# Four fused cross-attention layers on 8 cores: first loads split and reordered, rows broadcast later, slot sequences and merges replaced

**Profile.** One profiled execution on the slowest core, in us unless ns is written; L12 is line 12 of the kernel. 1 busy time (PEld: TensorE's weight loads), 2 busy tenths in 40 slices (PEclk: granted clock), 3 DMA queues, 4 the chain that ended last, 5 costly groups with the idle time before them and its releaser, 6 DMA issues.

```text
span 314.1 us, 4378 instructions; the slowest of 8 cores (306.4 to 314.1 us)
## 1 busy us (share of the span) xinstructions
PE 261.7 (83%) x1632; PEld 187.1 (60%) x1632; DVE 169.8 (54%) x351; ACT 143.9 (46%) x304; POOL 46.8 (15%) x83
## 2 busy tenths in 40 slices
PE   0159988879998989899783688999989997999993
PEld 0157555567764354557553355598778885788763
DVE  4015994339760457886614357772081665387504
ACT  1474667655213455696521237844103422556530
POOL 3310300211000303010101100020021041225402
PEclk9999999999999999999977759999999999799998
DMA  6599200000227277565007310000000000000001
GB/s 129 181 342 293 124 1 2 0 1 2 63 67 80 89 69 96 97 136 239 0 33 169 53 14 0 2 0 2 0 3 0 0 2 0 0 2 1 2 0 67
DMA packets 47310, 18.53 MB, mean 59 GB/s; under 512 B 41722, under 2 KB 45754, under 8 KB 46010
## 3 DMA queue, kind: packets, MB, share of 16 engines
q1 hardware_dynamic: 46858, 17.21, 22.8%
q10 hardware_dynamic: 432, 1.06, 1.6%
HBM read 15.15 MB, written 3.11 MB: 58 GB/s over the span
## 4 chain that ended last, share of the span: by engine, by line
PE 56%; DVE 15%; ACT 10%; DMA 8%; POOL 4%; issue 3%; SPq 3%; POOLq 0%; DVEq 0%; ACTq 0%
PE PA L889 18%; PE PD L889 13%; PE PA L1067 6%; DVE NM L752 4%; DMA XN<-scratch 3%; PE PD L1037 3%; DVE PB L756 3%; DMA CX<-ctx 3%; PE PD L1043 2%; SPq L428 2%; PE PD L1029 2%; POOL RSTD L482 2%; DMA scratch<-WIDE 2%; PE PA L1075 2%; PE PD L1056 2%
## 5 line engine op out<-in xcount | busy, mean ns | idle before, releaser
L752 DVE TENSOR_REDUCE NM<-PD 128x4 f32<-128x480 f32 (+2 forms) x72 | 44.7, 661 | 42.9 <-PE PD L1043 16.1
L643 ACT ACTIVATE PB<-PB 128x480 f32<-128x480 f32 (+1 forms) x68 | 40.3, 612 | 14.3 <-DVE PB L756 14.2
L660 ACT ACTIVATE PT<-PA 120x512 f32<-120x512 f32 (+1 forms) x56 | 31.9, 597 | 27.4 <-PE PA L1067 27.4
L756 DVE TENSOR_TENSOR PB<-PD,NM 128x480 f32<-128x480 f32 (+1 forms) x68 | 41.9, 658 | 0.0
L1067 PE MATMUL PA<-ID,PB 128*120 128x128 f32 (+1 forms) x272 | 40.1, 286 | 2.1 <-ACT PB L643 1.2
L1067 PEld LDWEIGHTS PA<-ID,PB 128*120 128x120 f32 (+1 forms) x272 | 31.2, 143 | 17.0 <-issue 7.6
L889 PE MATMUL PA<-XT,W 128*128 128x256 f32 x144 | 35.4, 400 | 0.7 <-ACT XT L579 0.7
L889 PEld LDWEIGHTS PA<-XT,W 128*128 128x128 f32 x144 | 28.1, 201 | 6.0 <-issue 1.0
L889 PE MATMUL PD<-W,WIDE 128*128 128x256 f32 x128 | 28.7, 381 | 1.2 <-ACT WIDE L636 0.7
L889 PEld LDWEIGHTS PD<-W,WIDE 128*128 128x128 f32 x128 | 23.9, 190 | 5.1 <-ACT WIDE L636 1.1
L889 PE MATMUL PA<-W,XT 128*128 128x256 f32 (+1 forms) x64 | 22.2, 495 | 1.0 <-ACT XT L579 0.5
(11 more groups left out here) (147 smaller groups left out, 390.7 us busy)
## 6 DMA issues: line engine op xcount, KB each, us to landing
W<-wall SPq DMA_DIRECT2D x9, 1024.0 KB, 13.5
scratch<-WIDE SPq DMA_DIRECT2D x8, 256.0 KB, 3.5
W<-wall ACTq DMA_DIRECT2D x2, 512.0 KB, 9.4
ROW<-rows SPq DMA_DIRECT2D x1, 1024.0 KB, 16.5
X<-x SPq DMA_DIRECT2D x2, 256.0 KB, 9.3
OT<-scratch SPq DMA_DIRECT2D x4, 128.0 KB, 4.1
XN<-scratch SPq DMA_DIRECT2D x4, 128.0 KB, 5.6
VS<-scratch SPq DMA_DIRECT2D x4, 128.0 KB, 5.7
```

The lines of the kernel that those rows point to most:

```text
L643: act.activation(p, p, ACT.Exp).then_inc(exp_done[s], 1)
L660: act.activation(dst, b.rearrange("p (h n) -> p h n", h=4), ACT.Copy).then_inc(a_empty[s], 1)
L752: done = own_later(dve.tensor_reduce(NM[s][:, (2 * i + e) % RING, 0:nh], tiles[e], AX.X, ALU.max, negate=True))
L756: dve.tensor_tensor(probs(s, blk, 2 * i + e)[:, 0:nh * n].rearrange("p (h n) -> p h n", h=nh), tiles[e], NM[s][:, (2 * i + e) % RING, 0:nh ...
```

**Old kernel.**

| | before |
|---|---|
| time, 3 runs | median 314.4 us (314.04 to 315.75) |
| the profiled execution | 316.22 us |
| span of its slowest core (core 6) | 314.1 us |
| spans of the 8 cores | 306.4 to 314.1 us |
| granted TensorE clock, by core | 0.958 (core 6) to 0.985 |
| TensorE busy | 261.7 us (83%) |
| VectorE busy | 169.8 us (54%) |
| ScalarE busy | 143.9 us (46%) |
| GpSimd busy | 46.8 us (15%) |

**Computes.**

```python
# L0: 16 heads of 16
q = rmsnorm(x, g_q) @ Wq;  c = rmsnorm(ctx, g_c);  k, v = c @ Wk, c @ Wv
x = rmsnorm(x + softmax(q k^T / 4, masked) v @ Wo, g_out)
# L1: token t sees context rows idx[t]-1 .. idx[t]+1
q = rmsnorm(x, gamma_q) @ Wq.T;  k, v = rmsnorm(ctx, gamma_kv) @ Wk.T, ... @ Wv.T
w = relu(q k^T / 4)**2 on those rows;  x = x + (w / max(sum w, 1e-6)) v @ Wo.T
# L2: q, k, v are reshaped (tokens, 256) -> (16, tokens, 16) without a transpose
x = ln(x + causal_attention(x @ w_qkv.T) @ w_sa_out.T)              # stage S
y = ln(x + attention(x @ wq.T, ctx @ wk.T, ctx @ wv.T) @ w_ca_out.T) # stage C
x = ln(y + relu(y @ w_ff1.T + b_ff1) @ w_ff2.T + b_ff2)             # stage F
# L3: 16 heads of 64, keys and values from ctx
x = layernorm(x + softmax(q k^T / 8) v @ W_O)                       # stage 3
```

**Patch.** The contexts of both slots are issued ahead of both x. ScalarE's queue loads the first weights in four parts of 256 KB (`k0`, `q0`, `v0`, `o0`) with a semaphore each, instead of two of 512 KB; the four parts cover the same block. The broadcast of the rows is issued after the weights of stage S, not after those of L1. All of both slots' sequences and all five merges are replaced. The scratch of the last layer norm's variance has a column of its own for each half. The work done is the same. Of the sequences only the lines of the start, of the passage from S to C and of stage F are shown here, and of the merges SyncE's and TensorE's.

```diff
 FOLLOWS = {"F1": "0", "F2": "1", "Q3": "V3", "O3": "S"}
 READERS = {"0": [("OUT", "0", 0)], "1": [("OUT", "1", 0)], "S": [("OUT", "S", 0)], "V3": [("v3", "3", 0), ("v3", "3", 1)]}
-WEIGHTS_OF = {"k": "kv0", "v": "kv0", "v3": "V3", "k3": "K3", "q3": "Q3", "OUT3": "O3", "f1": "F1", "f2": "F2"}
+WEIGHTS_OF = {"k": "k0", "q": "q0", "v": "v0", "v3": "V3", "k3": "K3", "q3": "Q3", "OUT3": "O3", "f1": "F1", "f2": "F2"}
...
@@ -85,38 +85,38 @@
 ORDER = [
-    "cnorm.0.0 cscale.0.0 masks.0.0 xnorm.0.0 xscale.0.0 cT.0.0 xT.0.0 k.0.0 q.0.0 v.0.0 km.0.0 S.0.0 "
...
-    "ckT.C.0 E.S.10 T.S.9 E.S.11 T.S.10 km.C.1 T.S.11 PV.S.1 OTT.S.1 ONT.S.0 OUT.S.0 ln.S.0 scale.S.0 "
-    "xT.C.0 qc.C.0 qout.C.0 qin.C.0 qpT.C.0 km.C.0 S.C.0 M.C.0 S.C.1 E.C.0 E.C.1 T.C.0 M.C.1 T.C.1 S.C.2 "
...
-    "cnorm.0.0 cscale.0.0 xnorm.0.0 xscale.0.0 cT.0.0 xT.0.0 q.0.0 k.0.0 masks.0.0 km.0.0 v.0.0 S.0.0 "
...
-    "M.S.5 load.F1.0 E.S.9 T.S.8 T.S.9 E.S.10 E.S.11 T.S.10 T.S.11 PV.S.1 OTT.S.1 ONT.S.0 OUT.S.0 ln.S.0 "
-    "scale.S.0 xT.C.0 ckT.C.0 qc.C.0 load.O3.0 km.C.0 qout.C.0 qin.C.0 qpT.C.0 S.C.0 M.C.0 km.C.1 E.C.0 "
...
-    "M.C.3 E.C.6 T.C.5 E.C.7 OTT.C.0 T.C.6 T.C.7 PV.C.1 OTT.C.1 ONT.C.0 OUT.C.0 ln.C.0 scale.C.0 k3.3.0 "
-    "k3.3.1 xT.F.0 f1.F.0 f1.F.1 f1.F.2 f1.F.3 f2.F.0 f2.F.1 ln.F.0 scale.F.0 xT.3.0 q3.3.0 q3.3.1 S.3.0 "
...
+    "cnorm.0.0 cscale.0.0 cT.0.0 xnorm.0.0 masks.0.0 k.0.0 km.0.1 km.0.0 xscale.0.0 xT.0.0 q.0.0 S.0.0 "
...
+    "ckT.C.0 T.S.9 E.S.10 E.S.11 T.S.10 T.S.11 PV.S.1 OTT.S.1 ONT.S.0 OUT.S.0 ln.S.0 scale.S.0 km.C.0 "
+    "xT.C.0 qc.C.0 qout.C.0 qin.C.0 qpT.C.0 S.C.0 M.C.0 S.C.1 E.C.0 M.C.1 E.C.1 T.C.0 E.C.2 E.C.3 T.C.1 "
...
+    "cnorm.0.0 cscale.0.0 cT.0.0 xnorm.0.0 k.0.0 km.0.1 xscale.0.0 km.0.0 masks.0.0 xT.0.0 q.0.0 S.0.0 "
...
+    "E.S.9 load.Q3.0 M.S.5 T.S.8 T.S.9 E.S.10 E.S.11 T.S.10 T.S.11 PV.S.1 OTT.S.1 ONT.S.0 OUT.S.0 ln.S.0 "
+    "scale.S.0 xT.C.0 ckT.C.0 km.C.0 qc.C.0 qout.C.0 qin.C.0 qpT.C.0 km.C.1 S.C.0 S.C.1 M.C.0 E.C.0 M.C.1 "
...
+    "k3.3.0 f1.F.0 f1.F.1 f1.F.2 f1.F.3 f2.F.0 f2.F.1 ln.F.0 scale.F.0 k3.3.1 xT.3.0 q3.3.0 q3.3.1 S.3.0 "
...
@@ -143,28 +143,28 @@
 
 TURNS = {
     "sp": [
-        0, 56, 71, 13, 5, 43, 52, 20, 89, 86, 1, 4,
+        0, 52, 68, 15, 2, 4, 18, 41, 40, 27, 86, 82, 4, 1,
...
     "pe": [
-        0, 5, 8, 1, 4, 2, 1, 3, 7, 1, 6, 6, 3, 3, 3, 4, 6, 1, 1, 4, 1, 4, 1, 1, 1, 3, 5, 3, 1, 1, 4, 5, 2, 2, 3, 1,
-        1, 1, 2, 1, 1, 1, 1, 2, 1, 3, 2, 2, 5, 3, 2, 1, 2, 1, 1, 1, 4, 4, 1, 1, 8, 3, 4, 1, 3, 2, 5, 2, 4, 7, 1, 7,
-        7, 4, 2, 2, 2, 1, 2, 1, 1, 4, 1, 3, 1, 7, 1, 5, 3, 1, 1, 6, 3, 1, 16, 6, 4, 7, 5, 1, 2, 6, 1, 1, 1, 3, 1, 4,
-        1, 2, 3, 2, 2, 1, 1, 1, 3, 1, 2, 5, 3, 1, 2, 1, 1, 1, 7, 2, 1, 2, 15, 5, 2, 2, 3, 1, 1, 6, 2, 2, 2, 7, 1, 8,
-        2, 13, 5, 3,
+        6, 3, 4, 2, 1, 5, 1, 2, 1, 4, 6, 3, 1, 1, 6, 1, 1, 3, 5, 4, 1, 1, 1, 1, 4, 1, 1, 4, 2, 3, 1, 2, 4, 2, 2, 1,
+        2, 4, 2, 2, 5, 1, 3, 3, 2, 1, 1, 2, 1, 2, 2, 2, 3, 2, 2, 1, 3, 2, 1, 1, 2, 4, 7, 3, 3, 1, 4, 1, 6, 2, 6, 7,
+        2, 1, 2, 7, 5, 4, 4, 2, 1, 3, 1, 2, 1, 4, 1, 8, 1, 5, 4, 1, 1, 6, 3, 2, 13, 3, 1, 2, 2, 7, 6, 2, 5, 1, 1, 2,
+        1, 3, 1, 2, 4, 7, 2, 2, 1, 1, 1, 1, 1, 1, 1, 1, 2, 6, 3, 1, 2, 1, 1, 1, 2, 1, 5, 4, 1, 2, 8, 1, 3, 4, 3, 1,
+        2, 1, 1, 2, 1, 2, 4, 4, 1, 4, 2, 6, 1, 9, 4, 4, 3, 4,
@@ -292,7 +292,7 @@
         PD = [stack.enter_context(nc.psum_tensor(f"PD{s}", [P, DEPTH, 512], F32)) for s in range(2)]
 
 
-        weights_in = {n: sem(f"weights_in_{n}") for n in [blk for blk, _ in BLOCK_WIDTHS] + ["kv0", *FOLLOWS]}
+        weights_in = {n: sem(f"weights_in_{n}") for n in [blk for blk, _ in BLOCK_WIDTHS] + ["k0", "q0", "v0", *FOLLOWS]}
@@ -371,6 +371,7 @@
 
             for s in range(B):
                 sp.dma_start(CX[s][:, :], ctx[s]).then_inc(ctx_loaded[s], 16)
+            for s in range(B):
                 sp.dma_start(X[s][:, :, :], x[s].rearrange("(t p) c -> p t c", p=P)).then_inc(x_loaded[s], 16)
             for s in range(B):
                 sp.dma_start(MCOL[s][:, :], mask[s:s + 1, :].rearrange("a n -> n a")).then_inc(marks_loaded[s], 16)
@@ -381,7 +382,7 @@
             for blk, width in BLOCK_WIDTHS[1:]:
                 sp.dma_start(W[:, at:at + width], wall[:, at:at + width]).then_inc(weights_in[blk], 16)
                 at += width
-                if blk == "1":
+                if blk == "S":
                     sp.dma_start(ROW[:, :, :], rows.rearrange("(a r) c -> a r c", a=1).to_broadcast([P, len(ROWS), D]))\
                       .then_inc(rows_in, 16)
 
@@ -472,14 +473,14 @@
             gp.wait_ge(consts, 5)
             sums = [0]
 
-            def rstd(s, n, src, eps, dst, ready):
+            def rstd(s, n, src, eps, dst, ready, at=0):
 
                 w = src.shape[-1]
-                gp.tensor_tensor(VAR[s][0:n, 0:w], src, EPS[0:n, eps:eps + w], ALU.add).then_inc(var_ready, 1)
+                gp.tensor_tensor(VAR[s][0:n, at:at + w], src, EPS[0:n, eps:eps + w], ALU.add).then_inc(var_ready, 1)
 
                 sums[0] += 1
                 gp.wait_ge(var_ready, sums[0])
-                gp.tensor_tensor(dst[0:n, 0:w], VAR[s][0:n, 0:w], NHALF[0:n, 0:w], ALU.pow).then_inc(ready, 1)
+                gp.tensor_tensor(dst[0:n, 0:w], VAR[s][0:n, at:at + w], NHALF[0:n, 0:w], ALU.pow).then_inc(ready, 1)
 
             for st in merged("gp"):
                 s, blk, i = st.slot, st.block, st.i
@@ -499,7 +500,7 @@
 
                     gp.wait_ge(moments[s], LN_NO[blk] + i)
                     if blk == "3":
-                        rstd(s, P, MV[s][:, i, 1:2], 4, RSTD[s][:, i:i + 1], rstd_ready[s])
+                        rstd(s, P, MV[s][:, i, 1:2], 4, RSTD[s][:, i:i + 1], rstd_ready[s], i)
                     else:
                         rstd(s, P, MV[s][:, :, 1:2].rearrange("p a b -> p (a b)"), 4, RSTD[s],
                              rstd_ready[s])
@@ -527,12 +528,12 @@
 
         @block.scalar
         def _(act):
-            half = BLOCK_WIDTHS[0][1] // 2
             act.wait_ge(ones_ready, 1)
             act.activation(WARM[:, :], ONEF[:, :], ACT.Exp)
             act.dma_start(COLS[:, :], cols).then_inc(cols_in, 16)
-            for at, part in ((0, "kv0"), (half, "0")):
-                act.dma_start(W[:, at:at + half], wall[:, at:at + half]).then_inc(weights_in[part], 16)
+            for name, part in (("k0", "k0"), ("q0", "q0"), ("v0", "v0"), ("o0", "0")):
+                at, width = offsets[name]
+                act.dma_start(W[:, at:at + width], wall[:, at:at + width]).then_inc(weights_in[part], 16)
             for s in range(2):
                 act.sem_inc(a_empty[s], DEPTH)
```

More of the change, by code:

```diff
@@ L145 @@
     "sp": [
-        0, 56, 71, 13, 5, 43, 52, 20, 89, 86, 1, 4,
+        0, 52, 68, 15, 2, 4, 18, 41, 40, 27, 86, 82, 4, 1,
     ],
     "gp": [
-        1, 1, 3, 19, 41, 25, 32, 47, 46, 44, 49, 30, 19, 10, 13, 25, 8, 6, 3, 13, 3, 2,
+        1, 1, 6, 5, 38, 40, 35, 42, 42, 36, 19, 9, 20, 32, 1, 1, 10, 9, 23, 13, 10, 19, 11, 12, 2, 3,
     ],
     "act": [
[4 rows of a table removed]
[4 rows of a table added]
     ],
     "dve": [
-        11, 9, 4, 1, 1, 3, 9, 3, 5, 11, 6, 4, 6, 6, 2, 3, 6, 4, 6, 4, 3, 4, 3, 11, 28, 13, 7, 4, 5, 2, 2, 8, 6, 12,
-        10, 9, 4, 12, 6, 7, 13, 5, 5, 5, 5, 7, 5, 7, 4, 4, 1, 4, 9, 3, 1, 2, 19, 10, 6, 7, 6, 17, 8, 6, 1, 8, 2, 5,
-        1, 1, 2, 1,
+        0, 8, 8, 1, 6, 4, 3, 5, 6, 7, 7, 7, 12, 3, 2, 6, 5, 4, 12, 9, 2, 9, 26, 13, 6, 2, 7, 3, 2, 12, 5, 9, 10, 11,
+        4, 8, 1, 4, 10, 3, 12, 8, 2, 2, 5, 10, 5, 2, 4, 4, 1, 10, 1, 2, 8, 2, 6, 5, 8, 4, 9, 5, 2, 8, 8, 17, 10, 8,
+        1, 1, 1, 4, 1, 2,
     ],
     "pe": [
[5 rows of a table removed]
[5 rows of a table added]
     ],
```

**Forecast.** TensorE was taken to bound the kernel once it runs, after an idle front. Taking 5 us off the first scores, shifting the whole dependent chain, with new sequences at about zero, gave 309.5 us, range 304.5 to 313.5.

**After the run.** The kernel now needs 3.6% less time.

| | before | after |
|---|---|---|
| time | median 314.22 us (313.33 to 315.75, 4 runs) | median 304.15 us (301.55 to 304.29, 4 runs) |
| ratio | | 0.964, 95% interval 0.9592 to 0.9689 |
| span of the profiled execution's slowest core | 314.1 us (core 6) | 302.6 us (core 1) |
| spans of the 8 cores | 306.4 to 314.1 us | 294.0 to 302.6 us |
| granted clock by core | 0.958 to 0.985 | 0.960 to 0.987 |

The kernel is 10 us faster, beyond the forecast range, with the same work.

The account below looks back on a forecast made before the run.

Parts of the forecast that it names:

- 5 us off the first scores: At the kernel's start: contexts issued first and split weights bring the first scores 5 us forward, shifting the whole chain.
- the landing of x at 10 to 11 us: At the start: x itself lands no earlier than 10 to 11 us, which caps the gain.
- 6 us earlier and not 4: ScalarE's first squares: second context lands near 6 us instead of 10, so squares start about 4 us earlier.
- the context's copies no longer stand behind the normalization of x: At the start: context copies from PSUM come free, taking back part of TensorE's 3.56 us idle before 20.43 us.
- The new sequences I price at about zero: Whole kernel: the replaced sequences were forecast to bring about zero gain.
- up to a microsecond: Behind the feed-forward's transposes: one key projection of slot 1 moves there and can fill up to a microsecond.
- The stall between S and C: TensorE's 5.4 us wait for the layer norm after self-attention, the longest later stall, was forecast to stay.
- the clock dip: In the stage of that layer norm wait: the granted clock of 0.80 was forecast to stay.
- The rows' broadcast: Needed only by the first output norm, tens of microseconds after it lands.

**Why the prediction was wrong.**

The prediction said 309.5 us, 304.5 to 313.5; the change gave 304.15 us against 314.22, about twice the forecast gain.

**The main cause.** The new order of the steps makes the gain, at its two ends, and not the new loads. With the sequences and merges alone, on the old loads, the kernel took 302.33 us (ratio 0.9627); the whole change has 0.964; with the loads alone it took 308.94 us (0.9843). On an average core, which blurs less with the clock that a single core gets, the spans are (3 to 10 runs each; from run to run the average of one kernel varies with a standard deviation of 0.4 to 1.3 us):

| kernel | average core, us | less than before |
|---|---|---|
| before | 309.4 | |
| loads alone | 305.6 | 3.8 |
| sequences alone | 298.2 | 11.2 |
| the whole change | 297.8 | 11.6 |
| the whole change, old order behind stage C | 302.4 | 7.0 |
| old loads and L0 steps, new order from L1 on | 304.8 | 4.6 |
| only the new order behind stage C | 304.8 | 4.6 |
| new loads and L0 steps, old order from L1 on | 304.5 | 4.9 |

The order behind stage C is worth 4.6 us, both when added alone and when taken out (302.4 less 297.8). The order in L1, S and C adds nothing on balance on the old start (304.8 both times). The order of the L0 steps is worth the remaining 6.6 us on the old loads with the new order behind it (304.8 less 298.2). The new loads add 0.4 us on top of both, below what these runs resolve. But the pieces do not simply add. With the new loads and the old order from L1 on, the new L0 steps brought only 1.1 us (305.6 less 304.5), and the new order in L1, S and C was then worth 2.1 us (304.5 less 302.4). With the old order behind the new L0 steps, L1 took 42.8 us instead of 40.4, most of the difference at a lower granted clock, and the head start was lost in part.

**The start: the mechanism held, its size and its owner did not.** The step "5 us off the first scores" was mis-sized. Medians over the cores give 27.1 us before and 18.6 us after for the first scores, 8.5 us, of which 7.6 us are left at L0's first output product. The loads by themselves did give 5.4 us (21.7 us); the other 3.1 us came with the order of the steps, which the prediction had at zero. The text capped the gain by the landing of x at 10 to 11 us. But the first slot's x had landed at 9.1 us on the slowest core of the changed kernel, where ScalarE's first work on x starts at 9.24 us, and by then the context is squared, scaled, transposed and copied and the key projection has begun. Only q waits for x.

Two things held the start up, and each side of the change removes the first. ScalarE began with the context of slot 1, issued third: it waited until 10.06 us. The new loads bring that context forward (squares at 4.0 us, 6 us earlier and not 4); the new order begins with slot 0, whose context was squared at 3.88 us even on the old loads. The second is a copy stuck behind other work in ScalarE's fixed order. The prediction held that with the change the context's copies no longer stand behind the normalization of x, and yet gave the new order no price. With the new loads and the old order they still stood there: TensorE had begun the transposes of the contexts at 8.2 us, yet ScalarE copied them at 15.38 us, behind the norms of both x, and TensorE stood 5.5 us (slowest core). The new order copies at 8.01 us. The Trainium skill, page "Perfetto Trace Analysis", section "Optimization Strategies", says that when the matmul engine idles for others, the engine that blocks the critical path is the one to work on; this case agrees, and the 5.5 us came from the place in the queue of copies that take 0.35 to 0.62 us each.

**"The new sequences I price at about zero" failed behind stage C.** In L1, in S and up to C's first output product it held: 1.4 us less, 1.5 more and 1.0 more by the medians of one execution each. From C's first output product to the last addition of L3 it did not: 104.4 us before, 98.0 after, and 99.4 with nothing changed but the order behind stage C. The prediction looked for stalls in the middle, where the largest one is, and judged the end by one key projection behind the feed-forward's transposes, "up to a microsecond". The second key projection moves too, behind the layer norm of stage F, and that is where the time went.

In the old order TensorE waits 1.75 us there for the second slot's layer norm, with no work in front of it, and then 0.7 us for a copy. In 30 of the 32 profiled cores with the old end (four kernels) the granted clock then goes to the lower level for 3.4 to 6.8 us; in none of the 32 with the new end, where the wait is 0.83 us. With only the order behind stage C changed, core 0 gained 5.3 us from C's first product to the end: 3.6 us are matmuls at the full clock, 1.7 us are idle time that went. On the changed kernel the old end costs 5.4 us by the medians of this stretch (103.4 for 98.0). Here more of it is idle time: 9.7 us on its core 1 against 6.5 us on core 1 of the changed kernel. The steps behind stage C were only moved together, so that the key projection does it is read from the trace and not shown by itself.

The last attention of one slot is no cause to speak of. It runs alone through VectorE, ScalarE and GpSimd in the old end, 7.8 us from its scores to their transposes, but TensorE is busy with the other slot for 9.79 of the 10 us from 290 to 300 us (core 6).

**What was right.** The stall between S and C stayed (5.4 us before, 5.7 us after), and so did the clock dip: 0.80 over 150 to 200 us on the slowest core of both. The rows' broadcast cost nothing that shows, though it was not moved by itself: VectorE's waits in the first output norm end with GpSimd's reciprocal root in both kernels (3.1 and 3.3 us on the slowest cores). The kernel did get faster, and more than half of it by way of an earlier start.

**Why the pieces look smaller by time than by core.** The new order from L1 on took 4.6 us off an average core but its ratio is only 0.9915, since a run is as long as its slowest core. Between S's and C's last products that kernel's cores take 55.0 to 58.5 us, by the clock they get. Before, part of such a spread evened out: the two cores that lost most up to C's first product (42 us, the others 38 to 39) needed 103 us behind it, most others 104.4, as the clock fell for longer there. With the new end every core needs the same, so the spread of the middle shows in full. What decides which core gets the longer one isn't known from these runs.

**What to carry to other kernels.**

In a fixed merge, read the short stalls at both ends of the program too: the longest stall may be immovable, while a wait of 1.75 us costs another 3.6 us where the granted clock falls behind it, and a projection that is free to move can stand in front of it. An early landing pays in full only if the engine that consumes it does not first stand for something later; check the consumer's place in its own queue before a load is split. When two orders are compared stage by stage, take a mark that has the same work in front of it in both. Where all cores run alike and the slowest counts, judge pieces by the average core too, as one core's extra clock drop hides 2 us.

**What the runs showed of the hardware.**

The same program in the same stretch is granted different clocks on cores of one execution: 0.93 on one core and 0.80 on another over 50 us, with 248 and 201 matmuls done, and spans of 304.2 and 307.6 us. TensorE had stood the same 7.4 us in two waits for the layer norm on both of them, so the waits do not tell which core gets the lower clock for longer. The Trainium skill, page "TensorE: Matmul & The Clock Gate", section "Part 1: The HAM clock gate", gives two levels, 1.2 and 2.4 GHz. The trace agrees: its clock is at 1.00 or 0.50, and 0.80 is a mean over stretches at either level. The same section says of a kernel's start that the number of matmuls at the lower level varies from run to run for the same kernel. Here the length differs from core to core in the middle of one execution.

A short stall goes with a drop here: with a wait of 1.75 us for the layer norm and one of 0.7 us right behind it, 30 of 32 cores went to the lower level, with 0.83 us none of 32. On core 0 of before, 16 matmuls then took 6.56 us that take 3.72 us at the full clock.

The new order of the L0 steps has a price at the clock. In the four kernels that have it, 20 of 32 profiled cores show a stretch at the lower level in the first 60 us; in the four with the old order none does, not even with the new loads, where the first scores come 5.4 us earlier. So it goes with the order and not with the early start as such. In the changed kernel core 1 has 0.94 over 20 to 40 us, and the slowest of its first score matmuls took 1,004 ns where the largest of before's is 667 ns. The three cores with the drop in L1 took 40.5 to 40.6 us for it, the others 39.0. The kernel with the new loads and new L0 steps but the old order behind them had a mean clock of 0.964 over its cores, against 0.972 before.
